# A graph layer with a routed feed-forward: rows normalised and split into f16 parts before the sort, expert numbers loaded tile by tile, and the weight copy shared 1536 to 512

### Which function is being tuned?

```python
# x: (16, 512, 128), adj: (16, 512, 512), all f32; 8 experts, the best 2 of each token
x = x + gnn(layernorm(x), adj)        # softplus(xn @ W_self + (I - A_norm) @ xn @ W_neigh)
x = x + ffn(layernorm(x))

def ffn(x):
    x_flat = x.reshape(-1, 128)
    gate_logits = x_flat @ Wg + bg + bias
    topk_vals, topk_idx = top_k(gate_logits, 2)
    topk_w = softmax(topk_vals)
    combine = (one_hot(topk_idx, 8) * topk_w[..., None]).sum(axis=1)
    h = relu(einsum('td,edh->teh', x_flat, W1) + b1)      # W1: (8, 128, 256)
    y = einsum('teh,ehd->ted', h, W2) + b2                # W2: (8, 256, 128)
    return einsum('ted,te->td', y, combine)
```

### What was edited?

Three things: (1) the graph stage's normalised row x2 is split into two f16 parts (leading and rest) on VectorE, and both are kept in `pay` and in the sorted rows, whose width goes from 136 to 260 f32; the sorted stage turns them with two f16 transposes and one ScalarE copy, and its normalisation and splitting of x (tn, th, tl) go; (2) the expert numbers are read for one tile at a time, one by ScalarE and two by VectorE; (3) of the 2048 f16 weight columns of a tile ScalarE copies 512, VectorE 1536 in two instructions.

```diff
-    ROW = D + 8
-    SHIFT, RSTD, WA, TOKEN = D, D + 1, D + 2, D + 4
+    LEAD, REST, WA, TOKEN = D, D + D // 2, 2 * D, 2 * D + 2
+    ROW = 2 * D + 4
...
+        def parts_of(row):
+            return row[..., LEAD:WA].bitcast(F16)
...
-        def expert_numbers(eng, n, i, stage, k):
...
+        def expert_numbers(eng, g, lo, hi):
             _, numbers = nc.values_load_multi_w_load_instructions(
-                table[0:1, bass.ds(first, count), 1 + k], engines=[eng.engine], min_val=0, max_val=E - 1,
+                table[0:1, bass.ds(g.n, 1), 1 + lo:1 + hi], engines=[eng.engine], min_val=0, max_val=E - 1,
...
         # GpSimd, scatter
                 pool.wait_ge(slot_ready, n)
+                pool.wait_ge(split_ready, n)
...
         # ScalarE, graph stage: second_normalise
+                after(act, split_ready, g.n - 1)
                 for t in range(T):
                     last = act.activation(x2[g.par][:, t, :], pay[g.par][:, t, 0:D], ACT.Identity,
-                                          bias=pay[g.par][:, t, SHIFT:SHIFT + 1], scale=pay[g.par][:, t, RSTD:RSTD + 1])
+                                          bias=norm2[g.par][:, 0, t:t + 1], scale=norm2[g.par][:, 1, t:t + 1])
...
         # ScalarE, sorted stage
-            def normal_row(g):
...
-                act.activation(tn[g.par][:], row[:, 0:D], ACT.Identity, bias=row[:, SHIFT:SHIFT + 1],
-                               scale=row[:, RSTD:RSTD + 1]).then_inc(tn_ready, 1)
-
-            def lead_x(g):
+            def turned_x(g):
                 act.wait_ge(t_made, g.n + 1)
-                act.activation(th[g.par][:], bank_t[g.par][:, 0:P], ACT.Identity, bias=1.0).then_inc(th_ready, 1)
+                act.activation(xt[g.par][:].rearrange("p i t -> p (i t)"), bank_t[g.par][:, 0:P].bitcast(F16),
+                               ACT.Copy).then_inc(xt_ready, 1)
...
             def place_weights(g):
                 after(act, y_made, g.n - (U - 1))
-                act.activation(w_two[g.out][:, 1].rearrange("p i h -> p (i h)"),
-                               w_all[:, bass.ds(experts[g.out], 1), :, :].rearrange("p e i h -> p (e i h)"),
+                e, = expert_numbers(act, g, 1, 2)
+                act.activation(w_two[g.out][:, 1, 0:ACT_PARTS].rearrange("p i h -> p (i h)"),
+                               w_all[:, bass.ds(e, 1), 0:ACT_PARTS, :].rearrange("p e i h -> p (e i h)"),
                                ACT.Copy).then_inc(w_placed_too, 1)
...
         # VectorE, graph stage
+            def split(g):
+                dve.wait_ge(x2_ready, g.n + 1)
+                after(dve, scattered[g.par], 16 * T * g.turn)
+                parts = parts_of(pay[g.par][:])
+                dve.tensor_scalar(parts[:, :, 0:D], x2[g.par][:], 1.0, None, ALU.add).then_inc(lead_ready, 1)
+                dve.wait_ge(lead_ready, g.n + 1)
+                dve.scalar_tensor_tensor(out=parts[:, :, D:2 * D], in0=x2[g.par][:], scalar=1.0, in1=parts[:, :, 0:D],
+                                         op0=ALU.add, op1=ALU.subtract).then_inc(split_ready, 1)
...
                 weave(g4 and place(g4), g4 and share(g4))
+                if g4:
+                    split(g4)
                 weave(g3 and second_root(g3), g1 and scale_rows(g1))
...
         # VectorE, sorted stage
-            def rest_x(g):
-                dve.wait_ge(th_ready, g.n + 1)
-                dve.scalar_tensor_tensor(out=tl[g.par][:], in0=bank_t[g.par][:, 0:P], scalar=1.0, in1=th[g.par][:],
-                                         op0=ALU.add, op1=ALU.subtract).then_inc(tl_ready, 1)
...
             def place_weights(g):
                 after(dve, y_made, g.n - (U - 1))
+                numbers = expert_numbers(dve, g, 0, 2)
                 dve.tensor_copy(w_two[g.out][:, 0].rearrange("p i h -> p (i h)"),
-                                w_all[:, bass.ds(experts[g.out], 1), :, :].rearrange("p e i h -> p (e i h)")
+                                w_all[:, bass.ds(numbers[0], 1), :, :].rearrange("p e i h -> p (e i h)"))
+                dve.tensor_copy(w_two[g.out][:, 1, ACT_PARTS:4].rearrange("p i h -> p (i h)"),
+                                w_all[:, bass.ds(numbers[1], 1), ACT_PARTS:4, :].rearrange("p e i h -> p (e i h)")
                                 ).then_inc(w_placed, 1)
...
         # TensorE, sorted stage
             def turn_rows(g):
-                pe.wait_ge(tn_ready, g.n + 1)
-                after(pe, tl_ready, g.n - 1)
-                pe.transpose(bank_t[g.par][:, 0:P], tn[g.par][:], ident[:]).then_inc(t_made, 1)
+                pe.wait_ge(tile_loaded[g.slot], 16 * (g.lap + 1))
+                after(pe, xt_ready, g.n - 1)
+                parts, turned = parts_of(rows_in[:, g.slot, :]), bank_t[g.par][:, 0:P].bitcast(F16)
+                pe.transpose(turned[:, 0:P], parts[:, 0:D], ident_h[:])
+                pe.transpose(turned[:, P:2 * P], parts[:, D:2 * D], ident_h[:]).then_inc(t_made, 1)
```

More of the change, by code:

```diff
@@ L59, in gnn_moe_kernel @@
         ident = sb("ident", [P, P])
+        ident_h = sb("ident_h", [P, P], F16)
         ones_bf = sb("ones_bf", [P, P], BF16)
@@ L135, in gnn_moe_kernel @@
         rs2 = pair_of("rs2", [P, 4, T])
+        norm2 = pair_of("norm2", [P, 2, T])
         x2 = pair_of("x2", [P, T, D])
@@ L170, in gnn_moe_kernel @@
         w_two = [sb(f"w_two{i}", [P, 2, 4, H], F16) for i in range(4)]
-        tn = pair_of("tn", [P, D])
-        th = pair_of("th", [P, P], F16)
-        tl = pair_of("tl", [P, P], F16)
+        xt = pair_of("xt", [P, 2, P], F16)
         hh = pair_of("hh", [P, 2 * HC * P], F16)
@@ L225, in gnn_moe_kernel @@
         w_placed, w_placed_too, sel_ready = sem("w_placed"), sem("w_placed_too"), sem("sel_ready")
-        tn_ready, t_made, th_ready, tl_ready = sem("tn_ready"), sem("t_made"), sem("th_ready"), sem("tl_ready")
+        t_made, xt_ready = sem("t_made"), sem("xt_ready")
+        lead_ready, split_ready, ident_made = sem("lead_ready"), sem("split_ready"), sem("ident_made")
         h_made, hh_ready, hl_ready = sem("h_made"), sem("hh_ready"), sem("hl_ready")
@@ L311, in gnn_moe_kernel @@
         U = 4
+        ACT_PARTS = 2
         POOL_BLANK, POOL_ALL = 7, 23
@@ L323, in __init__, with tile_pipeline @@
                 self.out, self.out_lap = i % U, turn * (RING // U) + i // U
-        def tile_pipeline(eng, stages, step, begin=None):
+        def tile_pipeline(eng, stages, step):
             def at(i):
@@ L332, in tile_pipeline @@
             for i in range(HEAD):
-                if begin and i % U == 0:
-                    begin(i, i)
                 step(*[at(i - j) for j in range(stages)])
@@ L337, in tile_pipeline @@
                 for i in range(HEAD, HEAD + RING):
-                    if begin and i % U == 0:
-                        begin(turn * RING + i, i)
                     step(*[Tile(i - j, turn) for j in range(stages)])
             for i in range(TILES, TILES + stages - 1):
-                if begin and i % U == 0:
-                    begin(i, i)
                 step(*[at(i - j) for j in range(stages)])
-        def expert_numbers(eng, n, i, stage, k):
[L348 to L352, removed]
+        def expert_numbers(eng, g, lo, hi):
             _, numbers = nc.values_load_multi_w_load_instructions(
-                table[0:1, bass.ds(first, count), 1 + k], engines=[eng.engine], min_val=0, max_val=E - 1,
+                table[0:1, bass.ds(g.n, 1), 1 + lo:1 + hi], engines=[eng.engine], min_val=0, max_val=E - 1,
                 skip_runtime_bounds_check_because="the table was made with numbers of experts alone")
-            slot = first if isinstance(n, int) else i - stage
-            return {(slot + t) % U: numbers[t] for t in range(count)}
+            return numbers
         FOLDS = 4
@@ L697, in _ @@
             pipeline(act, B, 5, graphs, between=between)
-            def normal_row(g):
-                act.wait_ge(tile_loaded[g.slot], 16 * (g.lap + 1))
-                after(act, t_made, g.n - 1)
-                row = rows_in[:, g.slot, :]
-                act.activation(tn[g.par][:], row[:, 0:D], ACT.Identity, bias=row[:, SHIFT:SHIFT + 1],
-                               scale=row[:, RSTD:RSTD + 1]).then_inc(tn_ready, 1)
-            def lead_x(g):
+            def turned_x(g):
                 act.wait_ge(t_made, g.n + 1)
-                act.activation(th[g.par][:], bank_t[g.par][:, 0:P], ACT.Identity, bias=1.0).then_inc(th_ready, 1)
+                act.activation(xt[g.par][:].rearrange("p i t -> p (i t)"), bank_t[g.par][:, 0:P].bitcast(F16),
+                               ACT.Copy).then_inc(xt_ready, 1)
             def lead_h(g):
@@ L713, in lead_h @@
                 act.activation(hh[g.par][:], bank_h[g.par][:], ACT.Relu).then_inc(hh_ready, 1)
-            experts = {}
-            def load_experts(n, i):
-                experts.update(expert_numbers(act, n, i, 1, 1))
             def place_weights(g):
                 after(act, y_made, g.n - (U - 1))
```

(46 more changed lines are left out.)

### What does the profiler show before the change?

One profiled execution on the slowest core, in us unless ns is written; L12 is line 12 of the kernel. 1 busy time (PEld: TensorE's weight loads), 2 busy tenths in 40 slices (PEclk: granted clock), 3 DMA queues, 4 the chain that ended last, 5 costly groups with the idle time before them and its releaser, 6 DMA issues. The chain is left out here.

```text
span 542.9 us, 13459 instructions
## 1 busy us (share of the span) xinstructions
PE 409.9 (75%) x3661; PEld 320.2 (59%) x3661; DVE 418.5 (77%) x1539; ACT 374.3 (69%) x948; POOL 269.3 (50%) x459
## 2 busy tenths in 40 slices
PE   2885876777678677867976821499998999999991
PEld 2533654565456555655764520487787787878881
DVE  3468678977887798879787658288888898888892
ACT  4625675576656665765664530499999999999990
POOL 6304355665466556555655463144555554554552
PEclk9979588858785878687677765599999999999996
DMA  7913133413331333143101000223333222211100
GB/s 236 332 39 99 38 114 122 137 44 116 117 116 56 116 121 111 47 131 121 40 21 36 10 27 16 66 84 102 109 101 85 65 70 70 70 44 43 37 4 1
DMA packets 50132, 45.00 MB, mean 83 GB/s; under 512 B 5904, under 2 KB 39338, under 8 KB 50101
## 3 DMA queue, kind: packets, MB, share of 16 engines
q1 hardware_dynamic: 45110, 35.99, 22.1%
q0 software_dynamic: 4992, 8.68, 4.8%
HBM read 33.96 MB, written 12.51 MB: 86 GB/s over the span
## 5 line engine op out<-in xcount | busy, mean ns | idle before, releaser
L564 POOL DMA_INDIRECT out_dram<-yo,rows_in x92 | 92.5, 1006 | 100.5 <-DVE yo L1029 69.3
L722 ACT ACTIVATE w_two<-w_all 128x1024 f16 x92 | 105.0, 1141 | 0.0
L537 POOL DMA_INDIRECT sorted_rows<-pay,slot x64 | 64.0, 1000 | 27.1 <-issue 26.8
L1215 PE MATMUL bank_a<-th,w_two 128*128 128x128 f16 x368 | 67.5, 221 | 7.6 <-DVE tl L1011 6.0
L1016 DVE SCALAR_TENSOR_TENSOR hl<-bank_a,hh 128x512 f16<-128x512 f32 x92 | 63.3, 688 | 12.7 <-ACT hh L713 12.2
L1085 PE MATMUL bank_z<-adj_t,sxn 128*128 128x512 f32 x128 | 68.5, 685 | 0.0
L1217 PE MATMUL bank_a<-th,w_two 128*128 128x128 f16 x368 | 67.4, 221 | 0.0
L1216 PE MATMUL bank_a<-tl,w_two 128*128 128x128 f16 x368 | 67.3, 221 | 0.0
L703 ACT ACTIVATE tn<-rows_in 128x128 f32<-128x128 f32 x92 | 52.4, 570 | 17.9 <-DMA rows_in<-sorted_rows 17.8
L713 ACT ACTIVATE hh<-bank_a 128x512 f16<-128x512 f32 x92 | 61.7, 671 | 1.0 <-PE bank_a L1217 0.9
L1100 PE MATMUL bank_g<-w_neigh_s,z_t 128*128 128x128 f32 x128 | 26.8, 374 | 45.4 <-DVE z_t L806 45.4
(11 more groups left out here) (229 smaller groups left out, 1391.1 us busy)
## 6 DMA issues: line engine op xcount, KB each, us to landing
adj_s<-in_adj_dram SPq DMA_DIRECT2D x16, 1024.0 KB, 6.4
rows_in<-sorted_rows SPq DMA_DIRECT2D x92, 68.0 KB, 1.8
x_s<-in_x_dram SPq DMA_DIRECT2D x16, 256.0 KB, 2.8
xr_s<-in_x_dram SPq DMA_DIRECT2D x16, 256.0 KB, 2.7
sorted_rows<-blank_rows SPq DMA_DIRECT2D x29, 68.0 KB
out_dram<-yo,rows_in POOLq DMA_INDIRECT x92
w1f<-in_L_ffn_W_dram SPq DMA_DIRECT2D x1, 1024.0 KB
sorted_rows<-pay,slot POOLq DMA_INDIRECT x64, 2.3
```

Source lines behind the costliest of these rows:

```text
L537: pool.indirect_dma_start(sorted_rows[:, :], bass.IndirectOffsetOnAxis(ap=slot[g.par][:, t:t + 1], axis=0), pay[g.par][:, t, :], None).the ...
L564: pool.indirect_dma_start(out_rows, bass.IndirectOffsetOnAxis(ap=rows_in[:, n % RING, TOKEN:TOKEN + 1].bitcast(I32), axis=0), yo[n % U][:] ...
L722: act.activation(w_two[g.out][:, 1].rearrange("p i h -> p (i h)"), w_all[:, bass.ds(experts[g.out], 1), :, :].rearrange("p e i h -> p (e i ...
L1215: pe.matmul(o, rest, th[g.par][:], start=True, stop=False)
```

### How fast was the old version?

| | |
|---|---|
| time, median of 3 | 541.45 us (541.09 to 542.52) |
| the profiled execution's own time | 544.61 us |
| its span | 542.9 us |
| mean granted TensorE clock | 0.831 |
| busy: PE, DVE, ACT, POOL | 75%, 77%, 69%, 50% of the span |
| graph stage | 0 to about 341 us |
| sorted stage | from 344 us, the first load of sorted rows, to the end |

### What did the forecast say?

VectorE was taken as nearest to bounding the graph stage and as the sorted stage's new bound after ScalarE. 541.45 us plus 11 (split) less 6 (tiles) gave 546.5 us; 547 us was expected, between 531 and 560 us.

### What happened to the run time?

Run time went up by 1.2%.

The changed kernel took 550.69 us (median of 4, 546.49 to 553.69) against 541.99 us for the kernel before: a ratio of 1.0122, 95% interval 1.0068 to 1.0175. It is slower, by about 1.2%. Measured once more, later, the ratio was 1.0142 (1.0072 to 1.0213). The profiled execution took 553.07 us, with a span of 551.4 us.

A forecast was written before the change was run, and what follows sets the result against it.

The forecast's parts named there:

- The graph stage pays 11 us: Graph stage: the split's two passes cost about 1.05 us, part regained, counted as 0.7 us a graph, 11 us in all.
- The 0.35 us regained: Graph stage: a later VectorE may miss a collision with GpSimd's xr_s sum, so 0.7 of 1.05 us a graph is counted.
- VectorE's waits don't absorb it: Graph stage: idle 1.80 us before pre and 1.38 us before lo follow VectorE's earlier work, so cannot absorb an addition.
- The bound of the sorted stage passes from ScalarE to VectorE: Sorted stage: ScalarE, pacing at 1.96 us a tile, loses normalisation and half its copy; VectorE then bounds at 1.9 us.
- The forecast return of 6 us: Sorted stage: going from 1.96 to 1.9 us a tile, 92 tiles give back about 6 us.
- The terms inside the 1.9 us: Sorted stage, VectorE per tile: 1.75 us own work, less 0.2 for tl, plus 0.2 half copy, plus 0.15 loads.
- VectorE's own work before: Sorted stage: VectorE's work per tile before the change, some 1.75 us, taken as 1.96 us less its idle time.
- the idle time of 0.2 us a tile: Sorted stage: VectorE's idle time, about 0.2 us a tile, from 4.9 us before hl, mostly waiting for ScalarE's hh.
- Losing tl: Sorted stage: VectorE drops tl, a quarter of hl's elements, saving about 0.2 us a tile.
- The loads of numbers: Sorted stage: VectorE loads two numbers a tile, about 0.5 us, mostly hidden behind hl, counted as 0.15 us.
- the half copy: Sorted stage: VectorE gains half a weight copy a tile, about 0.2 us of a full one's 420 ns.
- the sum: Whole kernel: 541.45 us before, plus 11 us in the graph stage, less 6 us in the tiles, makes 546.5 us.

### Why was the prediction right?

It forecast 547 us, slower, within 531 to 560 us, and 550.69 us was measured. The main cause of the outcome is the split: its two passes (0.42 and 0.69 us, 1.06 us together) stand in VectorE's order ahead of z_t, the copy that TensorE's next product waits for. With nothing but these passes added to the kernel before, it took 556.17 us, a ratio of 1.0212. With nothing but their width cut away from the changed kernel, it took 540.45 us, about 10 us less.

- **The graph stage pays 11 us.** This was forecast as 0.7 us for each of 16 graphs: 1.05 us of passes less what VectorE would regain by missing collisions with GpSimd. Measured: 1.06 us of passes and 11.0 us from the first z_t to the table, 0.69 us a graph. The mechanism held: beside GpSimd's instructions, VectorE's lost 3.3 us a step to being stretched instead of 4.0 us. The size is partly luck. The 0.35 us regained was a guess; some 0.7 us a step came back, and what the forecast left out took part of it away again: longer waits (about 0.3 us a step, with TensorE's neighbour product at 412 ns instead of 374) and the passes of the last two graphs, behind which nothing was regained.
- **VectorE's waits don't absorb it.** Right: the wait before pre, VectorE's first instruction on the neighbour product, was 2.28 us in the step shown where it had been 1.80 us, and the wait before lo, its copy of the gate's product, stayed at 1.38 us. The same passes moved behind the copy of z_t did fall into the wait before pre (1.22 us left), and that kernel took 537.09 us. The same work costs or doesn't by its place.
- **The bound of the sorted stage passes from ScalarE to VectorE, at 1.9 us a tile.** Right: 42 tiles in 80 us, 1.90 us each, and ScalarE waits 22.7 us of the 80. With the second expert's copy given back to ScalarE, a tile took 1.74 us and the kernel 535.94 us. The forecast return of 6 us was 5.3 us in the profiled execution and 8.3 us in a second trace.
- **The terms inside the 1.9 us were off and cancelled.** VectorE's own work before was put at 1.75 us a tile. From start to start, in a tile without a wait, it is about 1.67 us (0.61, 0.33, 0.26, 0.20, 0.27), and the idle time of 0.2 us a tile that was subtracted isn't all in the row named for it, which holds 4.9 us in 41 tiles. Losing tl was counted as 0.2 us gained, and gained nothing: ya to yo, the two halves of the weighted sum, took 0.46 us with tl between them and 0.45 us without, since yo waits for ya's end. The loads of numbers were counted as 0.15 us: two numbers take 526 ns, as interpolated, but VectorE's idle time before the copy behind them is 1.3 us in 42 tiles, 0.03 us each. Only the half copy, 0.20 us, was as forecast.
- **What the sum left out** is the start. In the profiled executions the spans differ by 8.5 us where 5 us were forecast, and 3.1 us of this lie before the first z_t, where TensorE's clock fell to 1.2 GHz earlier in the fold of the weights, long before the first split. A second trace of the changed kernel had a later start still (first z_t at 46.5 us instead of 40.1), with the clock recorded at full. Whether this belongs to the change isn't settled, nor whether it is what separates 546.5 from 550.69 us in the median.

### What carries over to other kernels?

Work moved to an engine that runs in a fixed order costs what it takes at the place where it stands. Put ahead of the instruction that feeds another engine, the split cost 11 us here; put behind it, into the wait for that engine's answer, the whole kernel took 537.09 us instead of 550.69 us. When the busiest engine of a stage is relieved, price the next one's instructions from start to start, for the gain ends there: here taking the normalisation and half of a copy off ScalarE, with VectorE loaded by that half, gave 0.05 us a tile, while leaving the copy where it was gave 0.21 us. An instruction that fills the wait between two dependent ones is free, and dropping it gains nothing. And undo a many-part change part by part, since a gaining and a losing half can look like one small loss.

### What did the runs show of the hardware?

- A load of numbers from SBUF into registers took 280 ns for one (ScalarE), 526 ns for two and 969 ns for four (VectorE). The load of two all but vanished behind an instruction from whose start the next one starts 0.61 us later: 0.03 us a tile was left.
- The collision with GpSimd works both ways. During the split's second pass (190.68 to 191.37 us), a 128x4 product on GpSimd took 0.65 us; the next one, clear of it, took 0.20 us:

```profile
190.77 0.65 POOL L517 TENSOR_TENSOR w<-w 128x4 f32<-128x4 f32 x1
191.50 0.20 POOL L518 TENSOR_TENSOR w<-w 128x4 f32<-128x4 f32 x1
```

- Rows of 1040 bytes instead of 544 cost the whole kernel nothing that can be measured: 541.03 us against 541.88 us for the kernel before beside it.
- The same eight pairs of products at the start took 1.12 us each at the upper clock level and 2.07 us at the lower, but in two traces all took about 2.07 us with the granted clock recorded as 1.00. Over the eight traces the first z_t came at 40.1 to 46.6 us, a spread of 6.5 us where the medians of the two kernels differ by 8.7 us: two spans are better compared from the first z_t on.
